# Attention on eight cores: the denominators of four score tiles taken together, with six exponential buffers

## The edit

The denominators are no longer taken after every group of two tiles. They are taken after every second group, for four tiles in one run. The exponentials and their low parts so live longer, and have six buffers each in place of four; ScalarE's wait before a write is moved from four tiles back to six. The room comes from a scratch of 4096 bytes for the DMA descriptors that GpSimd writes.

```diff
-    nc = bass.Bass("TRN2", target_bir_lowering=False)
+    nc = bass.Bass("TRN2", target_bir_lowering=False, dynamic_dma_scratch_size=4096)
...
-    R1_SZ = 110592
+    R1_SZ = 122880
...
-    a32 = [rb.take(f"a32_{i}", [128, 1024], F32) for i in range(4)]
-    alo = [rb.take(f"alo{i}", [128, 1024], BF16) for i in range(4)]
+    a32 = [rb.take(f"a32_{i}", [128, 1024], F32) for i in range(6)]
+    alo = [rb.take(f"alo{i}", [128, 1024], BF16) for i in range(6)]
...
             if T >= 2:
                 values(T - 2)
                 values(T - 1)
-                denominators(T - 2)
-                denominators(T - 1)
+            if T >= 4 and T % 4 == 0:
+                for i in range(4):
+                    denominators(T - 4 + i)
...
-            if T >= 4:
-                e.wait_ge(t_av, T - 3)
-            e.activation(out=a32[T % 4][:], in_=ps_s[T % 2][:], func=AF.Exp, scale=1.0 / (QKS * QKS),
+            if T >= 6:
+                e.wait_ge(t_av, T - 5)
+            e.activation(out=a32[T % 6][:], in_=ps_s[T % 2][:], func=AF.Exp, scale=1.0 / (QKS * QKS),
```

More of the change, by code:

```diff
@@ L279, in a_hi @@
     def a_hi(T, half):
-        return a32[T % 4][:, half * 512:(half + 1) * 512].bitcast(BF16)[:, 1:1024:2]
+        return a32[T % 6][:, half * 512:(half + 1) * 512].bitcast(BF16)[:, 1:1024:2]
     def quant_piece(i):
@@ L548, in values @@
                     rows = slice(64 * half, 64 * half + 64)
-                    aa = alo[T % 4][:, half * 512:(half + 1) * 512] if j == 2 else a_hi(T, half)
+                    aa = alo[T % 6][:, half * 512:(half + 1) * 512] if j == 2 else a_hi(T, half)
                     e.matmul(ps_avs[u % 2][rows, :], vv[:, kt * 128 + 64 * half: kt * 128 + 64 * half + 64], aa,
@@ L557, in denominators @@
             for half in range(2):
-                for j, aa in enumerate((a_hi(T, half), alo[T % 4][:, half * 512:(half + 1) * 512])):
+                for j, aa in enumerate((a_hi(T, half), alo[T % 6][:, half * 512:(half + 1) * 512])):
                     r0 = 64 * half + 32 * j
@@ L792, in vector_program @@
             e.wait_ge(s_exp, T + 1)
-            e.scalar_tensor_tensor(out=alo[T % 4][:], in0=a32[T % 4][:], scalar=1.0 / HALF_UP,
-                                   in1=a32[T % 4][:].bitcast(BF16)[:, 1:2048:2],
+            e.scalar_tensor_tensor(out=alo[T % 6][:], in0=a32[T % 6][:], scalar=1.0 / HALF_UP,
+                                   in1=a32[T % 6][:].bitcast(BF16)[:, 1:2048:2],
                                    op0=ALU.mult, op1=ALU.subtract).then_inc(v_alo, 1)
```

## The computation

```python
qn = q / jnp.maximum(jnp.linalg.norm(q, axis=-1, keepdims=True), EPS)
kn = k / jnp.maximum(jnp.linalg.norm(k, axis=-1, keepdims=True), EPS)
cos_dots = jnp.einsum('bhid,bhjd->bhij', qn, kn) * scale
attn = jax.nn.softmax(cos_dots, axis=-1)
out = jnp.einsum('bhij,bhjd->bhid', attn, v)
...
x = x + _L0_attn_ref(xn, ...) + _L0_ffn_ref(xn, ...)   # ffn: 1024 -> 4096 -> 1024, ternary weights
```

## The kernel as it stood

| | |
|---|---|
| time, median of 3 runs (lowest to highest) | 4014.46 us (3992.9 to 4081.64) |
| the profiled execution's own time | 4004.76 us |
| its span, slowest of 8 cores | 4002.9 us (cores: 3966.1 to 4002.9) |
| TensorE busy (PE) | 3793.8 us, 95% |
| VectorE busy (DVE) | 2110.4 us, 53% |
| ScalarE busy (ACT) | 1595.9 us, 40% |
| granted TensorE clock in 40 slices | 9 or 7 tenths; 9 in all slices of attention |
| the chain of work that ended last | PE 74%, DVE 9%, issue 8%, DMA 4%, ACT 4% |

### Profiler output for the unedited kernel

How to read it: one execution, slowest core, us unless ns; L and a number is a source line. 1 busy time by engine, 2 the same in 40 slices (tenths; PEclk the granted TensorE clock), 3 DMA queues, 4 the chain that set the end, 5 groups by cost and what they waited for, 6 DMA issues and landing times.

```text
span 4002.9 us, 65376 instructions; the slowest of 8 cores (3966.1 to 4002.9 us)
## 1 busy us (share of the span) xinstructions
PE 3793.8 (95%) x25653; PEld 1558.7 (39%) x25800; DVE 2110.4 (53%) x2541; ACT 1595.9 (40%) x1924; POOL 38.2 (1%) x76
## 2 busy tenths in 40 slices
PE   7969999999999999999999999999989999999999
PEld 3434444444333333333333333333334444444444
DVE  6634454443677777777777777777742201111010
ACT  3333222221555655555656656655610302112030
POOL 0000000000000000000000000000000000000000
PEclk9979999999999999999999999999999999999999
DMA  6554333232202002020110201002043101010000
GB/s 182 168 168 148 105 101 100 90 111 95 96 28 80 28 7 75 28 80 28 49 42 22 74 28 73 21 24 77 21 137 103 63 22 43 11 53 11 32 0 32
DMA packets 112954, 265.53 MB, mean 66 GB/s; under 512 B 6544, under 2 KB 72208, under 8 KB 106256
## 3 DMA queue, kind: packets, MB, share of 16 engines
q1 hardware_dynamic: 102288, 211.01, 15.8%
q0 software_dynamic: 10368, 50.34, 3.8%
HBM read 181.63 MB, written 79.69 MB: 65 GB/s over the span
## 4 chain that ended last, share of the span: by engine, by line
PE 74%; DVE 9%; issue 8%; DMA 4%; ACT 4%; SPq 1%; DVEq 0%; ACTq 0%; POOL 0%; POOLq 0%
PE ps_wa L500 8%; PE ps_wb L500 8%; PE ps_wa L536 7%; PE ps_av L550 6%; PE ps_wc L550 6%; PE ps_wc L627 6%; PE ps_wa L612 5%; PE ps_wb L612 5%; PE ps_wb L536 5%; DVE alo L793 4%; PE ps_x L560 3%; PE ps_wc L560 3%; ACT a L954 3%; PE ps_av L627 3%; PE ps_x L627 3%
## 5 line engine op out<-in xcount | busy, mean ns | idle before, releaser
L793 DVE SCALAR_TENSOR_TENSOR alo<-a 128x1024 bf16<-128x1024 f32 x1024 | 1210.1, 1215 | 434.1 <-ACT a L954 434.1
L954 ACT ACTIVATE a<-ps_wa,consts 128x1024 f32<-128x1024 f32 x512 | 570.5, 1114 | 724.0 <-PE ps_wa L536 724.0
L954 ACT ACTIVATE a<-ps_wb,consts 128x1024 f32<-128x1024 f32 x512 | 567.2, 1108 | 0.2 <-PE ps_wb L536 0.2
L973 ACT ACTIVATE hh_sb<-ps_wa,b1cs 128x512 bf16<-128x512 f32 x64 | 44.0, 687 | 634.9 <-PE ps_wa L612 634.9
L827 DVE SCALAR_TENSOR_TENSOR hl_sb<-h32b,hh_sb 128x512 bf16<-128x512 f32 x128 | 88.6, 692 | 358.1 <-ACT h32b L975 358.1
L550 PE MATMUL ps_wc<-a,vph 128*64 128x512 bf16 x1024 | 208.4, 403 | 50.0 <-DVE alo L793 50.0
L550 PE MATMUL ps_av<-a,vph 128*64 128x512 bf16 x1024 | 207.8, 401 | 39.9 <-DVE alo L793 39.9
L536 PE MATMUL ps_wa<-qph,kth 64*128 64x512 f16 x1024 | 200.9, 389 | 1.9 <-ACT a L954 1.4
L550 PE MATMUL ps_wc<-a,vpl 128*64 128x512 bf16 x1024 | 202.0, 389 | 0.0
L550 PE MATMUL ps_av<-a,vpl 128*64 128x512 bf16 x1024 | 201.1, 387 | 0.0
L536 PE MATMUL ps_wb<-qph,kth 64*128 64x512 f16 x1024 | 195.3, 377 | 4.2
(11 more groups left out here) (158 smaller groups left out, 6153.2 us busy)
## 6 DMA issues: line engine op xcount, KB each, us to landing
xnat<-x_all POOLq DMA_DIRECT2D x32, 512.0 KB, 4.5
wt<-W1T POOLq DMA_DIRECT2D x8, 2048.0 KB, 10.3
wt<-W2T POOLq DMA_DIRECT2D x32, 512.0 KB, 4.8
wt<-W1T SPq DMA_DIRECT2D x8, 2048.0 KB, 14.8
wt<-W2T SPq DMA_DIRECT2D x32, 512.0 KB, 3.5
wst<-w_qkv SPq DMA_DIRECT2D x12, 1024.0 KB, 6.4
kscr_hi<-stg_h SPq DMA_DIRECT2D x16, 512.0 KB, 3.0
kscr_lo<-stg_l SPq DMA_DIRECT2D x16, 512.0 KB, 4.3
```

What stands on the lines that cost most here:

```text
L793: e.scalar_tensor_tensor(out=alo[T % 4][:], in0=a32[T % 4][:], scalar=1.0 / HALF_UP, in1=a32[T % 4][:].bitcast(BF16)[:, 1:2048:2], op0=ALU ...
L954: e.activation(out=a32[T % 4][:], in_=ps_s[T % 2][:], func=AF.Exp, scale=1.0 / (QKS * QKS), bias=exp_bias).then_inc(s_exp, 1)
L973: e.activation(out=hh_sb[:, ft * CH:(ft + 1) * CH], in_=hslots[ft % 4], func=AF.Relu, bias=b1c[:, ft:ft + 1])
```

## Measured

Run time went down by 0.62%.

The changed kernel takes 0.9938 of the time of the kernel before, with a 95% interval of 0.9913 to 0.9963. That is about 25 us of 4,000. The medians of 22 runs each are 4003.76 us (3968.87 to 4425.48) and 4029.65 us (3992.9 to 4563.47). Both sets hold some executions disturbed on one die, which the ratio leaves out, so the ratio is the number to read.

What follows compares the result with a forecast made beforehand. The prediction took TensorE to set the pace in attention. From 4014 us it subtracted 36 for fewer changes of matmul kind and added 6 for VectorE, giving 3984 us, with a range of 3945 to 4022.

Steps and rivals of the forecast that it cites:

- The main cause: In attention TensorE sets the pace and loses 0.09 us per change of matmul kind; two groups have five changes, not six.
- The size of a pair of changes: Around the denominators: 0.23 us for two changes, becoming one of 0.09; 0.14 us saved per double group, 36 us.
- The loss to VectorE: In attention, groups without denominators take slack from VectorE's bursts, longer groups give it back: net loss of 6 us.
- The buffers bring nothing: In attention ScalarE waits for scores; in both orders denominators freeing a buffer are issued before those scores: no gain.

## Looking back

### Why the prediction was right, and where its terms were off

The forecast was 3984 us from 4014, 30 us less, and no difference of 2%. Measured was a ratio of 0.9938 (0.9913 to 0.9963), about 25 us less.

**The main cause is confirmed.** TensorE sets the pace in attention, and between two kinds of matmul (scores, values, denominators) it loses about 0.1 us. Taking the denominators behind every second group of two tiles leaves five such changes in two groups where there were six. A double group is so one short group, without denominators, and one long group with those of four tiles. Undisturbed, that is where it waits for nothing, it went from 6.85 us to 6.74 or 6.75 us; 256 of them make about 27 us. With the same matmuls of the kernel before ordered so that each group had two changes more, the undisturbed group grew from 3.425 to 3.66 us and the kernel took 1.012 times its time (1.0103 to 1.0136). With the buffers changed and the order left alone the ratio was 0.9998 (0.9977 to 1.0020).

The three kinds differ in the part of the array that they use: 64 rows by 128 columns, 128 by 64, and 128 by 32. The Trainium skill says in "TensorEngine Tiling (Array Packing)", Key Properties, that a change of tiling mode, unlike a change of tile within a mode, drains TensorE. The trace fits this: 0.31 us from the last pair of one mode to the first of another, 0.22 within a mode, and the weight load of the new mode doesn't start ahead of its matmul. That it is the mode, and not something else in which the kinds differ, was not tried: no run here changed one without the other.

**The size of a pair of changes was too large.** The prediction took 0.23 us for the two changes around the denominators, and so 0.14 us saved in a double group, 36 us in all. It had priced a step of four denominator matmuls at 0.22 us, as for the other kinds. The group with denominators behind it is 3.89 us long and the one without 2.85, and two blocks of two tiles become one block of four. From the last values to the next scores are 0.89 us with the denominators of two tiles, and 1.35 us with those of four, so a tile's denominators take 0.23 us. That leaves 0.89 - 0.23 - 2 x 0.23 = 0.20 us for the two changes, and 0.1 us is saved per double group: 27 us where 36 were forecast.

**The loss to VectorE was foreseen at the wrong size.** The prediction said that groups without denominators take slack from VectorE's bursts and that the longer groups give it back, for a net loss of 6 us. Both halves are in the trace, and they cancel. VectorE splits off the low part of each exponential, which TensorE needs for the values. It also quantises weights twice in a unit (a pair of heads and 512 queries, 32 tiles), 2.0 us of work each time, behind tiles 12 and 26. TensorE's waits behind them were 1.09 and 1.09 us before; they became 0.61 us behind tile 12, whose scores now lie in a long group, and 1.65 us behind tile 26, whose scores lie in a short one. Recorded waits for low parts rose from 83.2 to 94.6 us, 11 us, but they are a poor measure. A wait is recorded from the modelled end of the matmul ahead, which lies 0.38 us behind its start while the next could have started after 0.22 us; so each wait costs about 0.15 us more than is recorded, and one too short to be recorded still costs time. The starts of the groups count all of it: over all cores and all units but the first, leaving out groups with a lower granted clock, the groups lost 3.46 us per unit over their undisturbed step to late low parts before, and 3.45 us after. So this term was close to nothing where 6 us were forecast.

That the placing of the burst is what counts was shown by moving the second quantising of the changed kernel from tile 26 to tile 24, whose scores lie in a long group: the recorded waits fell to 61.0 us and the kernel to 0.9868 of the time before (0.9849 to 0.9887), a gain of about 28 us on top.

**The buffers bring nothing: right, with a condition.** The prediction said that ScalarE waits for scores and not for buffers, in both orders. That holds with six. With the new order and only four, ScalarE waited up to the end of each long group for its buffer, 3.55 us of idle time in the group looked at, and the kernel took 4374.23 us.

**What the forecast left out.** The shorter steps are worth 27 us and late low parts nothing, but the mean core gained only 23.0 us in attention. The difference lies in groups that fell into a short stretch of lower granted clock. On the mean core there were 4.4 of them before and 7.2 after, and they lost 8.5 us over the undisturbed step before and 14.7 after, their waits included; all other groups together lost 141 us before and 140 after. Each trace is one execution, so part of this can be chance. Part of it comes with the new order: in 3 of the 32 units the wait at the second quantising was not 1.65 but 1.91 to 2.01 us, on every core, and with 11 of these 24 waits such a stretch began. In the kernel before and with the quantising at tile 24, none of the 256 waits at the second quantising was so long, and none had a stretch with it. So the loss of about 4 us that stood against the gain is near the 6 us of the forecast by luck: it has another cause. The range of 3945 to 4022 us was wide chiefly because the median that it started from moves by more than the effect.

### What to carry to other kernels

Where TensorE sets the pace and works with several tile shapes, count the changes of shape per round and read the step from pair to pair across one: 0.31 us against 0.22 here, so that one change less in 6.85 us gained 0.6% of the kernel. Batch the rarest shape only with the buffers to do it: with four the same order cost 9%. A longer round makes slack uneven, so afterwards put the bursts of the helping engine where the slack is longer; here this gained about as much again as the change itself.

### What the runs showed of the hardware that was not expected

A single long wait can cost more than itself. In the kernel before, on core 2, the values waited 2.04 us for a low part, because the quantising ahead of it had waited 0.86 us for the DMA of its weights (first line). The timeline there:

```profile
1515.87 0.75 DVE L766 TENSOR_SCALAR wqt<-wt,rcol 128x1024 fp8e4<-128x1024 f32 x1 [0.86 <-DMA wt<-W1T]
...
1519.31 0.64 PE L550 MATMUL ps_wc<-a,vph 128*64 128x512 bf16 x2 [2.04 <-DVE alo L793]
...
1519.71 0.66 PE L550 MATMUL ps_wc<-a,vpl 128*64 128x512 bf16 x2
1520.14 0.66 PE L550 MATMUL ps_wc<-alo,vph 128*64 128x512 bf16 x2
...
1522.11 0.63 PE L536 MATMUL ps_wa<-qpl,kth 64*128 64x512 f16 x2
1522.54 0.44 PE L536 MATMUL ps_wa<-qph,ktl 64*128 64x512 f16 x2
```

The busy times of three stretches around it (length, then PE, PEld, DVE, ACT, POOL with instructions, granted clock, DMA share, GB/s):

```profile
1512.00:1518.00 6.00, 5.27 (x48) 1.75 (x44) 4.10 (x5) 4.12 (x4) 0.00 (x0) 1.00 0.29 126
1519.00:1522.00 3.00, 2.69 (x16) 0.69 (x18) 2.43 (x3) 0.00 (x0) 0.00 (x0) 0.54 0.03 5
1522.60:1528.00 5.40, 5.40 (x52) 2.06 (x50) 2.58 (x3) 3.56 (x4) 0.00 (x0) 1.00 0.00 0
```

After the wait the pairs step by 0.40 to 0.43 us in place of 0.22, for about 3 us, at a granted clock of 0.54, the lower of the two levels for nearly all of it. Then full speed is back. The group from the scores ahead of the wait to the next scores (1515.02 to 1521.71) took 6.69 us in place of 3.43: 2.04 us are the recorded wait, and most of the other 1.2 us the slow stretch behind it. From 1030 us on this trace has 11 such stretches in attention, over all cores, and each goes with a wait like this one: 16 waits at the first quantising of a unit lasted from 1.89 to 4.78 us, and with 11 of them the clock fell. It fell with none of the other 496 waits at the quantisings, most of them of 1.09 us and none over 1.73.
